# Layer 1's scores in three PSUM banks, eight probability copies moved from ScalarE to VectorE, dummy products moved to the V product's bank

### Which function is being tuned?

```python
def layer(x, context):                       # layer 1
    h = layernorm(x) ; x = x + mha(h, h)             # 16 heads of 8
    h = layernorm(x) ; x = x + mha(h, context)
    h = layernorm(x)
    return x + gelu(h @ w1.T + b1) @ w2.T + b2

def mha(q_in, kv_in):
    q, k, v = heads(q_in @ wq.T + bq), heads(kv_in @ wk.T + bk), heads(kv_in @ wv.T + bv)
    p = softmax(q @ k.T * HD ** -0.5)
    return merge(p @ v) @ wo.T + bo
```

### What was edited?

Layer 1's scores go round three banks, as layer 0's do, instead of two. In exchange dummies no longer write the third score bank but the last 128 columns of the PV bank, after a wait for whoever read that bank last. ScalarE's list loses T37 and, of the 16 copies of layer 1, T43, T44, T45, T51, T52, T54, T55 and T57; VectorE's list gains them. The list of TensorE holds 52 dummies instead of 28: 14 more from the first gate product to layer 1's first scores (SP40), 1 more from there to o43, 6 more from o43 to unit 5's first scores (SP50), and 3 more from there to o53. Some tasks of layer 1 change places in the lists.

```diff
@@ ORDER["pe"], from layer 0's feed-forward part on (the two lists in full)
-        ... o30 PV33 o31 o32 o33 gate00 up00 down00 ln21 gate01 up01
-        down01 k51 ln30 q41 q40 ln31 k40 k42 k43 SP40 vbias01 k50 k41 SP41 T40 T41 vbias00 T42 v41 SP42 v40 R40 T43 PV40 T44
-        R41 SP43 T45 PV41 R42 T46 PV42 T47 o40 R43 PV43 o41 o42 o43 warm00 v50 warm00 ln40 warm00 warm00 q50 warm00 q51 SP50
-        warm00 warm00 warm00 warm00 T50 SP51 warm00 warm00 T51 T52 R50 SP52 T53 R51 PV50 T54 SP53 T55 PV51 R52 T56 PV52 T57
-        o50 R53 o51 PV53 o52 o53 warm00 warm00 warm00 warm00 ln50 warm00 warm00 up10 up11 down10
+        ... o30 PV33 o31 o32 o33 gate00 up00 warm00 warm00 down00
+        ln21 gate01 up01 down01 k51 warm00 warm00 ln30 warm00 warm00 warm00 q40 q41 warm00 ln31 k40 k42 warm00 warm00 warm00
+        warm00 k43 warm00 warm00 k41 SP40 k50 warm00 SP41 vbias00 T40 T41 SP42 v40 vbias01 T42 R40 T43 v41 SP43 PV40 T44 T45
+        PV41 R42 R41 T46 T47 PV42 o40 R43 PV43 o41 o42 o43 warm00 warm00 warm00 warm00 warm00 warm00 warm00 warm00 ln40 warm00
+        warm00 q50 warm00 q51 SP50 warm00 warm00 warm00 warm00 v50 SP51 warm00 warm00 warm00 T51 warm00 T50 SP52 R50 warm00
+        T53 T52 SP53 PV50 T54 T55 R51 PV51 T56 R52 T57 PV52 o50 R53 PV53 o51 o52 o53 warm00 warm00 warm00 warm00 ln50 warm00
+        up10 warm00 up11 down10
@@ ORDER["act"], units 4 and 5
-        gate00 gate01 k51 q41 q40 k40 k42 k43 S40 S41 k50 k41 S42 T40 S43 T41 v41 T42 v40 R40 S44 S45 T43 R41 T44 S46 T45 S47
-        R42 T46 T47 R43 q50 q51 v50 S50 S51 T50 S52 S53 T51 R50 T52 S54 S55 T53 R51 T54 S56 T55 R52 S57 T56 T57 R53 up10 up11
+        gate00 gate01 k51 q40 k40 k42 q41 k43 k41 S40 k50 S41 S42 T40 S43 v40 T41 S44 T42 v41 S45 R40 S46 S47 R41 R42 T46 T47
+        R43 q50 q51 S50 v50 S51 S52 S53 T50 S54 R50 S55 T53 S56 S57 R51 T56 R52 R53 up10 up11
@@ ORDER["dve"], units 4 and 5
-        ... k51 ln31 q40 k40 k42 S40 k43 S41 vbias01 q41 S42
-        k50 S43 R40 k41 R41 vbias00 S44 S45 PV40 S46 R42 S47 PV41 PV42 R43 PV43 add40 stat40 z40 ln40 q50 S50 S51 q51 S52 R50
-        S53 R51 S54 S55 PV50 R52 S56 S57 PV51 R53 PV52 PV53 add50 stat50 z50 ln50 down10
+        ... k51 ln31 k40 q40 k42 q41 k43 S40 S41 k41 S42
+        S43 R40 k50 vbias00 S44 R41 S45 vbias01 T43 S46 S47 R42 PV40 T44 T45 PV41 R43 PV42 PV43 add40 stat40 z40 ln40 q50 S50
+        q51 S51 S52 R50 S53 T51 S54 R51 S55 T52 S56 S57 PV50 R52 T54 T55 R53 PV51 T57 PV52 PV53 add50 stat50 z50 ln50 down10
@@ score_bank_of
-    return g % SCORE_BANKS if g < 4 * BLOCKS else g % 2
+    return g % SCORE_BANKS
@@ TensorE
-                blocks_scored = 0
+                pv_read = None
...
                         pe.wait_ge(ones_set, 1)
-                        if blocks_scored >= SCORE_BANKS:
-                            n = max(n for n in range(min(blocks_scored, 4 * BLOCKS)) if score_bank_of(n) == SCORE_BANKS - 1)
-                            pe.wait_ge(probs_ready, nth(probs_ready, *block_task("S", n)))
-                        mm(score_bank[SCORE_BANKS - 1][:, 0:P], ones[:, 0:P], ones[:, 0:P], start=True, stop=True)
+                        if pv_read is not None:
+                            pe.wait_ge(*pv_read)
+                        mm(pv_bank[:, 3 * P:4 * P], ones[:, 0:P], ones[:, 0:P], start=True, stop=True)
...
                         last.then_inc(pv_done, 1)
+                        pv_read = (out_of_pv(u), nth(out_of_pv(u), *task))
...
                         last.then_inc(side_ready, 1)
+                        if task == LAST_UP:
+                            pv_read = (act0_ready, nth(act0_ready, *task))
```

More of the change, by code:

```diff
@@ L70 @@
         T20 PV13 SP22 o12 o13 T21 v11 SP23 T22 ln11 PV20 q30 q31 T23 T24 SP30 PV21 T25 o20 T26 SP31 PV22 T27 T30 SP32 PV23 o21
-        T31 T32 SP33 PV30 T33 T34 o22 o23 T35 PV31 T36 T37 PV32 ln20 o30 PV33 o31 o32 o33 gate00 up00 down00 ln21 gate01 up01
-        down01 k51 ln30 q41 q40 ln31 k40 k42 k43 SP40 vbias01 k50 k41 SP41 T40 T41 vbias00 T42 v41 SP42 v40 R40 T43 PV40 T44
-        R41 SP43 T45 PV41 R42 T46 PV42 T47 o40 R43 PV43 o41 o42 o43 warm00 v50 warm00 ln40 warm00 warm00 q50 warm00 q51 SP50
-        warm00 warm00 warm00 warm00 T50 SP51 warm00 warm00 T51 T52 R50 SP52 T53 R51 PV50 T54 SP53 T55 PV51 R52 T56 PV52 T57
-        o50 R53 o51 PV53 o52 o53 warm00 warm00 warm00 warm00 ln50 warm00 warm00 up10 up11 down10
+        T31 T32 SP33 PV30 T33 T34 o22 o23 T35 PV31 T36 T37 PV32 ln20 o30 PV33 o31 o32 o33 gate00 up00 warm00 warm00 down00
+        ln21 gate01 up01 down01 k51 warm00 warm00 ln30 warm00 warm00 warm00 q40 q41 warm00 ln31 k40 k42 warm00 warm00 warm00
[4 more added lines that the diff above has]
+        up10 warm00 up11 down10
     """,
@@ L79 @@
         PV00 v03 k10 T03 S05 S06 T04 PV01 k12 S07 T05 S10 k11 T06 PV02 k13 S11 T07 S12 PV03 T10 S13 S14 T11 S15 T12 v10 T13
-        PV10 S16 v13 q20 S17 T14 PV11 T15 S20 q21 T17 T16 S21 PV12 S22 S23 PV13 T20 S24 v11 T21 S25 S26 T22 q30 q31 T23 PV20
-        T24 S27 S30 T25 PV21 T26 S31 S32 T27 PV22 T30 S33 S34 T31 PV23 S35 T32 S36 T33 PV30 S37 T34 T35 PV31 T36 T37 PV32 PV33
-        gate00 gate01 k51 q41 q40 k40 k42 k43 S40 S41 k50 k41 S42 T40 S43 T41 v41 T42 v40 R40 S44 S45 T43 R41 T44 S46 T45 S47
-        R42 T46 T47 R43 q50 q51 v50 S50 S51 T50 S52 S53 T51 R50 T52 S54 S55 T53 R51 T54 S56 T55 R52 S57 T56 T57 R53 up10 up11
+        PV10 S16 v13 q20 S17 T14 PV11 T15 S20 q21 T16 T17 S21 PV12 S22 S23 PV13 T20 S24 v11 T21 S25 S26 T22 q30 q31 T23 PV20
+        T24 S27 S30 T25 PV21 T26 S31 S32 T27 PV22 T30 S33 S34 PV23 T31 S35 T32 S36 T33 PV30 S37 T34 T35 PV31 T36 PV32 PV33
+        gate00 gate01 k51 q40 k40 k42 q41 k43 k41 S40 k50 S41 S42 T40 S43 v40 T41 S44 T42 v41 S45 R40 S46 S47 R41 R42 T46 T47
+        R43 q50 q51 S50 v50 S51 S52 S53 T50 S54 R50 S55 T53 S56 S57 R51 T56 R52 R53 up10 up11
     """,
@@ L88 @@
         N14 z10 N15 S16 ln10 S17 q20 N16 N17 S20 N20 S21 S22 S23 N21 q21 N22 N23 S24 S25 add10 stat11 N24 z11 ln11 S26 N25 S27
-        N26 q30 S30 N27 q31 S31 S32 N30 N31 N32 S33 S34 S35 N33 N34 S36 N35 S37 N36 scale10 add20 N37 stat20 z20 ln20 add30
-        stat21 up00 z21 ln21 down00 stat30 up01 z30 down01 stat31 ln30 z31 k51 ln31 q40 k40 k42 S40 k43 S41 vbias01 q41 S42
-        k50 S43 R40 k41 R41 vbias00 S44 S45 PV40 S46 R42 S47 PV41 PV42 R43 PV43 add40 stat40 z40 ln40 q50 S50 S51 q51 S52 R50
-        S53 R51 S54 S55 PV50 R52 S56 S57 PV51 R53 PV52 PV53 add50 stat50 z50 ln50 down10
+        N26 q30 S30 N27 q31 S31 S32 N30 N31 N32 S33 S34 S35 N33 N34 S36 N35 S37 N36 scale10 add20 N37 stat20 z20 T37 ln20
+        add30 stat21 up00 z21 ln21 down00 stat30 up01 z30 down01 stat31 ln30 z31 k51 ln31 k40 q40 k42 q41 k43 S40 S41 k41 S42
+        S43 R40 k50 vbias00 S44 R41 S45 vbias01 T43 S46 S47 R42 PV40 T44 T45 PV41 R43 PV42 PV43 add40 stat40 z40 ln40 q50 S50
+        q51 S51 S52 R50 S53 T51 S54 R51 S55 T52 S56 S57 PV50 R52 T54 T55 R53 PV51 T57 PV52 PV53 add50 stat50 z50 ln50 down10
     """,
@@ L95 @@
         stat00 stat01 z00 z01 wsplit02 wsplit10 wsplit03 wsplit11 stat10 stat11 z10 stat20 z11 z20 stat21 z21 stat30 stat31
-        R40 z31 R41 z30 R42 R43 stat40 R50 z40 R51 R52 R53 stat50 z50
+        z31 z30 R40 R42 R41 R43 stat40 R50 R51 R52 R53 z40 stat50 z50
     """,
@@ L623, in _ @@
                         g = BLOCKS * u + 2 * i
-                        blocks_scored += 2
                         for n in (g, g + 1):
```

### What does the profiler show before the change?

The page is one execution under the profiler, slowest core; times in us unless marked ns, Lnnn a source line. Parts: engine busy times, 40 slices in busy tenths (PEclk is TensorE's granted clock), DMA queues, the critical chain, the costliest instruction groups (busy, mean ns, idle before and its releaser), DMA issues. The chain is left out here.

```text
span 156.3 us, 3533 instructions; the slowest of 8 cores (152.5 to 156.3 us)
## 1 busy us (share of the span) xinstructions
PE 136.3 (87%) x1204; PEld 109.6 (70%) x1204; DVE 96.7 (62%) x278; ACT 109.3 (70%) x333; POOL 20.0 (13%) x40
## 2 busy tenths in 40 slices
PE   7199789999999999999999997869888667999863
PEld 6167376789887798798889887647765555766752
DVE  0275639989899569986789426776753334344230
ACT  3137654899987979689989671788998146787602
POOL 3130393000001000200000312100021100200020
PEclk9999987999999999999999999999999997555999
DMA  4899999910000000000000000000000000000000
GB/s 89 190 295 282 287 303 362 332 42 6 0 0 4 0 0 4 0 2 4 0 4 0 2 0 4 0 0 2 0 4 0 0 4 0 0 0 2 4 2 17
DMA packets 4001, 8.79 MB, mean 56 GB/s; under 512 B 816, under 2 KB 1552, under 8 KB 3856
## 3 DMA queue, kind: packets, MB, share of 16 engines
q1 hardware_dynamic: 3584, 7.88, 16.9%
q0 software_dynamic: 112, 0.39, 1.1%
q10 hardware_dynamic: 288, 0.29, 0.9%
HBM read 8.50 MB, written 0.07 MB: 55 GB/s over the span
## 5 line engine op out<-in xcount | busy, mean ns | idle before, releaser
L819 ACT ACTIVATE probs<-bank,neg_max 128x256 f32<-128x256 f32 x96 | 45.0, 486 | 8.1 <-DVE neg_max L917 6.6
L917 DVE TENSOR_REDUCE neg_max<-bank 128x2 f32<-128x512 f32 x48 | 31.8, 683 | 10.2 <-PE bank L655 7.7
L673 PE MATMUL bank<-ident,probs 128*128 128x128 f32 x192 | 31.5, 299 | 1.4 <-ACT probs L819 1.3
L831 ACT ACTIVATE probsT<-bank 128x512 f32<-128x512 f32 x47 | 28.4, 615 | 3.5 <-PE bank L673 3.4
L673 PEld LDWEIGHTS bank<-ident,probs 128*128 128x128 f32 x192 | 23.6, 153 | 6.7 <-ACT probs L819 3.0
L925 DVE TENSOR_SCALAR probs<-probs,rd 128x256 f32<-128x256 f32 x64 | 21.5, 378 | 1.1
L819 ACT ACTIVATION_READ_ACCUMULATOR probs<-bank,neg_max 128x1 f32 x96 | 20.8, 217 | 0.0
L701 PE MATMUL bank<-probsT,v 128*64 128x128 f32 x256 | 17.5, 279 | 0.0
L466 POOL TENSOR_TENSOR rstd<-ve,half_neg 128x1 f32<-128x1 f32 x10 | 5.7, 576 | 82.3 <-DVE ve L879 82.3
L701 PEld LDWEIGHTS bank<-probsT,v 128*64 128x64 f32 x256 | 13.6, 136 | 2.4 <-issue 1.2
L725 PE MATMUL bank<-wo_s,o_un 128*128 128x128 f32 x80 | 12.7, 289 | 0.0
(11 more groups left out here) (105 smaller groups left out, 221.4 us busy)
## 6 DMA issues: line engine op xcount, KB each, us to landing
wo_s<-in_wo SPq DMA_DIRECT2D x1, 1024.0 KB, 15.4
probsT<-in_wqk_sa SPq DMA_DIRECT2D x3, 256.0 KB, 8.3
wv_sa_s<-in_wv_sa SPq DMA_DIRECT2D x1, 512.0 KB, 9.7
wq_ca_s<-in_wq_ca SPq DMA_DIRECT2D x1, 512.0 KB, 12.6
wo_s<-in_wo SPq DMA_DIRECT2D x1, 512.0 KB, 15.0
vcols<-in_vcols SPq DMA_DIRECT2D x1, 512.0 KB, 16.4
w_0s<-in_w SPq DMA_DIRECT2D x1, 512.0 KB, 16.4
wqk_sa_s<-in_wqk_sa SPq DMA_DIRECT2D x1, 512.0 KB, 17.0
```

The source lines that it names most:

```text
L673: last = nc.tensor.transpose(t_bank[g % 2][:, kb * 256 + j * P:kb * 256 + (j + 1) * P], probs[:, g % 4, j, kb * P:(kb + 1) * P], ident[:, :])
L819: last = fn(probs[:, g % 4, j, :], score_bank[score_bank_of(g)][:, j * S:(j + 1) * S], ACT.Exp, bias=neg_max[:, g % 4, j:j + 1], accum_out ...
L831: fn(probsT[:, g % 4, :, :].rearrange("p a b -> p (a b)"), t_bank[g % 2][:, :], ACT.Copy).then_inc(t_copied_act, 1)
L917: nc.vector.tensor_reduce(neg_max[:, g % 4, :], scores, AX.X, ALU.max, negate=True).then_inc(max_done, 1)
```

### What were the times without the change?

| | |
|---|---|
| measured, median of 3 (lowest to highest) | 159.03 us (157.63 to 159.32) |
| the profiled execution's own time | 158.45 us |
| its span on core 0, the slowest | 156.3 us |
| its spans on all cores | 152.5 (core 3) to 156.3 us |
| mean granted TensorE clock, core 0 / 3 / 7 | 0.945 / 0.998 / 0.965 |
| busy on core 0: TensorE, VectorE, ScalarE | 136.3, 96.7, 109.3 us |

### What was expected?

ScalarE was taken as closest to the limit in layer 1, with unit 5's loop waiting on scores. The sum was 159.0 - 2.2 - 1.5 - 1.2 + 1.0 = 155.1 us, between 152.0 and 158.0 us.

### Did it help?

The edit saved 3.4% of the run time.

The changed kernel took 153.63 us (median of 5 runs), the kernel before 159.32 us in the same comparison: a ratio of 0.9656, 95% interval 0.9588 to 0.9725. A few executions in which cores ran at a lower clock for much longer (one after, 167.03 us; before, up to 170.90 us) are in the medians but not in the ratios. The profiled execution took 152.39 us, its slowest core (core 1) 149.7 us, all eight cores 148.3 to 149.7 us.

A forecast was written before the change was run, and what follows sets the result against it.

The forecast's parts named there:

- The loop of unit 5: Unit 5: with three banks and copies moved to VectorE, the two-block loop shrinks from 3.35 to about 2.6 us, gaining 2.2 us.
- Unit 4: Unit 4 of layer 1: three copies leave nearly full ScalarE, 1.8 us, of which 1.5 us is counted as gain.
- The price of the dummies: 24 more dummies, some 7 us of TensorE, mostly in its idle time during normalisations; charged as 1.0 us lost.
- The clock: Core 0 lost 2.4 us at clock 0.64; more dummies before and in unit 5 may win back half, 1.2 us.
- The way to the other side: Layer 1: dummies delay first scores, VectorE's copies hold up maxima, clock still falls; 3 us lost, 160 us; slower with 0.07.

### Why was the prediction right?

- **The main cause.** The gain is the third bank, VectorE's copies and the task lists that go with them, all in layer 1's two attention units. On cores at full clock these went from 17.78 to 15.00 us and from 17.24 to 14.06 us, 6.0 us in all, of which 0.9 us was given back ahead of the first scores. Put in one after the other, the third bank took 0.2 us off unit 4 and 0.9 us off unit 5, the changed lists 1.0 and 0.4 us more, and moving the copies 1.5 and 1.9 us. Neither bank nor copies do it alone. With the third bank alone the kernel took 160.81 us (ratio 1.0126), as five of eight cores lost the clock; at full clock its unit 5 took 16.3 us. With all of the change but two banks the kernel took 163.93 us (1.038) and unit 5 17.2 us. With bank and lists but the copies back on ScalarE it took 156.65 us (0.9888). With all of it: 153.63 us (0.9656).

- **The loop of unit 5: right in mechanism, sized too small.** The prediction had the next scores start after the first block of a pair and the copies leave ScalarE, and the loop of two blocks fall from 3.35 to 2.6 us, worth 2.2 us. It fell to 2.44 us, three repeats gave 2.73 us, and the end of the unit 0.45 us more: 3.18 us. What the prediction did not say is why it needs both. On core 3 of the kernel before, with two banks, ScalarE has 1.54 us between the end of one pair's exponentials (137.07 us, where the first copy starts) and the first exponential of the next (138.61), set by scores and maximum. Its two copies and an r copy sit in just that gap. Take the copies out and the gap is idle: in a run with two banks, one copy fewer in such a loop and no maximum held up, it still took 3.35 us. Take the wait out and the copies fill the time: with the third bank alone the loops took 3.0 to 3.1 us.

- **Unit 4: too small.** Three copies off ScalarE were counted as 1.5 us, and that is what they are worth (16.51 us with them back, 15.00 without). The other 1.3 us of the 2.8 was put at nothing: 0.2 us came with the bank alone and 1.0 us with the new lists. Against the latter stand 0.76 us more ahead of the first scores, where one more product now runs. From the first gate product to unit 4's add the kernel gained 31.67 - 29.82 = 1.85 us.

- **The price of the dummies: right sum, wrong reason.** 1.0 us was charged for 24 new dummies; the stretch ahead of layer 1's first scores did grow by 0.93 us. Taking out its 14 dummies gave back only 0.17 us: they sit in waits of TensorE. The rest, 0.76 us, is left by the new order of tasks, which puts one more k product ahead of the scores. The other ten show no cost: with and without them the stage between the units took 5.50 us and the units 15.0 and 14.1 us at full clock.

- **The clock: right in kind, its size open.** On the slowest core of the kernel before unit 5 had taken 2.4 us more than on another, at a granted clock of 0.64 against 1.00; half of that, 1.2 us, was credited to dummies that keep the clock up. What the stages at full clock leave of the difference between the medians is 0.7 us, and no run isolates it. With the 28 dummies of before, the changed kernel took 154.76 us, a ratio of 0.975 against 0.9656 with all 52: some 0.0094 x 159 = 1.5 us, though the two intervals (0.9665 to 0.9834, 0.9588 to 0.9725) overlap. The traces are plainer: with 28 dummies all eight cores fell to half clock in or between units 4 and 5, with 52 none did. In the kernel before, with 28 dummies too, only two of eight fell there; and over the executions compared 20 of its 48 cores, each counted in each execution, had a mean granted clock of 0.998 or more, 3 of 24 with the change and 28 dummies, 20 of 32 with 52. So part of the new dummies' work seems to be to make good what the change itself would have lost.

- **The sum.** At full clock the stages give + 0.93 - 2.78 - 3.18 = - 5.03 us; the medians differ by 5.69 us, and the rest, 0.7 us, is put down to the clock. The forecast of 155.1 us was 1.5 us too high: the two units brought 2.3 us more than counted and the clock, by this rest, 0.5 us less. That the total came closer than its terms is partly luck.

- **The way to the other side.** Copies in VectorE's list that hold up the maxima were named as the danger. In the changed lists the copy looked at in unit 5 ends before the scores for the next maxima do. In the lists of before, with two banks and the copies put into VectorE's list so that one stands ahead of a pair's second maximum, they did hold them up: unit 5 took 18.4 us instead of 17.2.

### What carries over to other kernels?

When two limits lie side by side in a loop (here a wait for a bank, and an engine whose other work fills that wait), removing one shows little: look whether the work of the one fills the wait of the other, and remove both in one change. A rotation over more banks pays more with task lists that let the scores run earlier (here 1.2 us over both units with the old lists, 2.6 with the new ones), and a list made for three banks can be worse than the old one on two: here, with the copies moved as well, unit 4 took 19.1 us instead of 17.8. Dummies in waits were nearly free (14 of them cost 0.17 us), but judge them by the clock of every core and not by the slowest one alone.

### What did the runs show of the hardware?

The granted clock of TensorE fell to 0.50, 1.2 of 2.4 GHz, with no wait of TensorE over 1.84 us nearby. In the changed kernel with the dummies of before, core 7's clock, which had been down for a while in unit 4 too, fell between units 4 and 5, in the second of these windows; in the first TensorE was busy for 0.89 of 2 us (columns as above):

```profile
122.00:124.00 2.00, 0.89 (x6) 0.76 (x7) 0.75 (x2) 0.00 (x0) 0.49 (x1) 1.00 0.00 0
124.00:126.00 2.00, 1.80 (x10) 1.50 (x10) 0.52 (x2) 0.97 (x3) 0.00 (x0) 0.64 0.04 8
126.00:128.00 2.00, 1.66 (x8) 1.47 (x9) 0.95 (x3) 0.70 (x3) 0.00 (x0) 0.50 0.00 0
128.00:130.00 2.00, 2.00 (x12) 1.77 (x10) 0.94 (x3) 0.96 (x4) 0.00 (x0) 0.50 0.00 0
```

Between the same two points, unit 4's add and unit 5's first scores, TensorE was busy for 3.03 of 5.50 us on that core, part of it at half clock, and 3.84 of 5.50 us on core 1 of the changed kernel, which held full clock:

```profile
120.84:126.34 5.50, 3.03 (x20) 2.44 (x19) 2.28 (x8) 1.31 (x4) 0.55 (x1) 0.84 0.01 3
```

```profile
122.16:127.66 5.50, 3.84 (x31) 3.35 (x30) 2.29 (x8) 1.50 (x4) 0.55 (x1) 1.00 0.00 0
```

The Trainium skill, page "TensorE: Matmul & The Clock Gate", section "What's actually happening", says that the array's clock is gated to half by how busy the engine has recently been; the two windows agree: the less busy core is the one that fell. Dummies alone do not secure it: with all 52 of them and all else of the change, but two banks, seven of eight cores fell to half clock in unit 4 or 5; on the eighth, which held it, TensorE's waits for ScalarE in unit 4 went up to 2.33 us. The loss depends on the place: in the changed kernel with 28 dummies, a fall early in the stage between the units made that stage 0.5 to 0.6 us longer, one in unit 4 made unit 4 1.1 us longer, and one late in the stage between, which lasted into unit 5, made unit 5 2.6 us longer.
